# First chunk's scores in a buffer of their own for odd batches, side pieces at fixed places, router work one pair earlier

**Profiler page.** One profiled execution on the slowest core, in us unless ns is written; L12 is line 12 of the kernel. 1 busy time (PEld: TensorE's weight loads), 2 busy tenths in 40 slices (PEclk: granted clock), 3 DMA queues, 4 the chain that ended last, 5 costly groups with the idle time before them and its releaser, 6 DMA issues. The chain is left out here.

```text
span 1730.1 us, 25245 instructions
## 1 busy us (share of the span) xinstructions
PE 1549.0 (90%) x7555; PEld 1089.3 (63%) x7555; DVE 1131.5 (65%) x1868; ACT 895.3 (52%) x1279; POOL 809.9 (47%) x414
## 2 busy tenths in 40 slices
PE   6876898999989898989998989898999999898897
PEld 3346666666766666666676666666666666665574
DVE  4348766767676767676767676766767676768445
ACT  4235665555555555555565556565555555554111
POOL 2003555555454545455555555555555454554610
PEclk9998999999999999999999999999999999998798
DMA  5000000000000000000000000000000000000000
GB/s 161 13 18 1 1 36 36 37 36 36 36 36 36 36 36 36 36 33 27 31 27 31 29 35 36 36 36 36 36 36 36 36 36 36 37 18 0 1 1 22
DMA packets 15059, 54.92 MB, mean 32 GB/s; under 512 B 919, under 2 KB 6122, under 8 KB 15022
## 3 DMA queue, kind: packets, MB, share of 16 engines
q1 hardware_dynamic: 15022, 54.46, 8.3%
HBM read 53.54 MB, written 0.92 MB: 31 GB/s over the span
## 5 line engine op out<-in xcount | busy, mean ns | idle before, releaser
L453 POOL TENSOR_TENSOR arena<-arena 125x896 f32<-125x896 f32 x128 | 269.6, 2106 | 669.8 <-ACT arena L993 663.9
L1264 DVE TENSOR_TENSOR arena<-arena,ps 125x896 f32<-125x896 f32 x352 | 380.4, 1081 | 188.4 <-PE ps L703 116.9
L453 POOL TENSOR_TENSOR arena<-arena,ring 125x896 f32<-125x896 f32 x192 | 426.3, 2220 | 17.0 <-POOL arena L453 0.5
L703 PE MATMUL ps<-q_hi,ctxT_hi 128*125 128x448 f32 x768 | 348.1, 453 | 48.8 <-ACT arena L987 47.3
L987 ACT ACTIVATE ring<-ps 125x896 f32<-125x896 f32 x192 | 176.3, 918 | 401.8 <-PE ps L737 207.5
L737 PE MATMUL ps<-ring,ctx_nat 125*128 125x448 f32 x768 | 327.2, 546 | 0.0
L703 PE MATMUL ps<-q_hi,ctxT_lo 128*125 128x448 f32 x768 | 281.6, 367 | 0.0
L703 PE MATMUL ps<-q_lo,ctxT_hi 128*125 128x448 f32 x768 | 281.4, 366 | 0.0
L737 PE MATMUL ps<-arena,ctx_nat 125*128 125x448 f32 x640 | 271.2, 547 | 3.4 <-ACT arena L993 1.1
L703 PEld LDWEIGHTS ps<-q_hi,ctxT_hi 128*125 128x125 f32 x768 | 143.4, 187 | 112.0 <-ACT arena L987 72.5
L1278 DVE TENSOR_TENSOR ring<-ring,ps 125x896 f32<-125x896 f32 x192 | 201.5, 1077 | 0.0
(11 more groups left out here) (194 smaller groups left out, 1771.2 us busy)
## 6 DMA issues: line engine op xcount, KB each, us to landing
ctx_raw<-in_ctx_dram SPq DMA_DIRECT2D x32, 750.0 KB
ctx_nat<-in_ctx_dram SPq DMA_DIRECT2D x32, 750.0 KB
w_sb<-in_L_ffn_W_dram SPq DMA_DIRECT2D x1, 1024.0 KB
resid<-in_x_dram SPq DMA_DIRECT2D x1, 896.0 KB, 5.7
out_dram<-ctx_raw SPq DMA_DIRECT2D x4, 224.0 KB, 2.5
ctx_raw<-in_L_xattn_WQ_dram SPq DMA_DIRECT2D x1, 512.0 KB
w_sb<-in_L_xattn_WK_dram SPq DMA_DIRECT2D x1, 512.0 KB
w_sb<-in_L_xattn_WV_dram SPq DMA_DIRECT2D x1, 512.0 KB
```

The lines of the kernel that those rows point to most:

```text
L453: g.tensor_tensor(summed, chunk[0] if j == 1 else summed, chunk[j], ALU.add).then_inc(s["prob_added"], 1)
L703: m = mm(score_ps[j % 2][:, half, :], cx[k][:, rows], q[k][:, cols], start=(n == 0), stop=(n == 2))
L1264: v.tensor_tensor(run_max, ring[0] if j == 1 else run_max, score_ps[j % 2], ALU.max).then_inc(s["maxed"], 1)
```

**Timings so far.**

| what | before |
|---|---|
| time, median of 3 runs | 1734.18 us (1728.21 to 1737.29) |
| the profiled execution's own time | 1731.82 us |
| its span | 1730.1 us |
| granted TensorE clock, mean | 0.975 of full speed |
| TensorE matmul busy | 1549.0 us (90%) |
| VectorE busy | 1131.5 us (65%) |
| ScalarE busy | 895.3 us (52%) |
| GpSimd busy | 809.9 us (47%) |

**Reference program.**

```
x = x + self_attention(layernorm(x))            # an LSTM sets Gaussian windows; first 200 us
# cross attention, Q = layernorm(x), K = V = ctx_1024:
q = (Q @ WQ).reshape(N, ql, HEADS, DK)
k = (K @ WK).reshape(N, kl, HEADS, DK)
v = (V @ WV).reshape(N, kl, HEADS, DV)
compat = jnp.einsum('nqhk,nlhk->nhql', q, k) / math.sqrt(DK)
weights = jax.nn.softmax(compat, axis=3)
attn = jnp.einsum('nhqk,nkhv->nqhv', weights, v).reshape(N, ql, HEADS * DV)
x = x + (attn @ WO + bO)
# feed-forward, on layernorm(x):
expert_idx = jnp.argmax(x @ W_router, axis=-1)
h = jax.nn.gelu(jnp.einsum('th,ehi->tei', x, W1) + b1, approximate=False)
intermediate = jnp.einsum('te,tei->ti', jax.nn.one_hot(expert_idx, E), h)
y = layer_norm(intermediate @ Wo + bo + x)      # added to x
```

**Modification.** For batches with odd number, chunk 0's scores go to `x_halves`, a buffer that only the feed-forward sublayer used, so that two batches in a row have different buffers for chunk 0; ScalarE copies chunk 0 of the next batch before the exponentials of the batch in hand, not after them, and waits for the readers of two batches ago. The side pieces get new places, mostly places 0 and 2 of a chunk, where they had places 1 and 3; ScalarE now reads a piece at place 0 ahead of its copy of the same chunk's scores, and VectorE subtracts (`late_turns`) in the same chunk's turn, not in the next one's. `query_hi` and `query_lo` come one chunk earlier. The third layer normalisation of the first 12 pairs, the tokens' turns and the logits move from the last pair to the pair before, the one-hot work to the first batch of the last pair. Of the four experts' weights, the first two are split in halves by GpSimd as before but earlier, the other two by ScalarE and VectorE beside the last batch.

```diff
--- before.py
+++ after.py
@@ -119,6 +119,11 @@
         run_max = cut(HQ, CR).rearrange("p (a b) -> p a b", a=2)
         ring.append(wo_raw[0:CR].rearrange("p f n -> p (f n)")[:, 0:HQ].rearrange("p (a b) -> p a b", a=2))
         ring += [sb(f"ring{n}", [CR, 2, HALF])[:] for n in range(len(ring), CH)]
+        first_odd = x_halves[0:CR].bitcast(F32).rearrange("p (a b) -> p a b", a=2)
+
+        def kept(k, j):
+
+            return first_odd if k and j == 0 else ring[j]
 
         at[0] = 0
         W = PAIRS * TOK
@@ -201,7 +206,7 @@
             "ident_r_made scored maxed copied run_turned max_found spread_ps subbed prob_done "
             "prob_added weighted u_act u_dve sums_ps recip_done projected head_added x2_done "
             "pick_e_made pick_e_sb rows_ps rows_copied logit_ps logits_read onehot_step onehot_made onehotT_ps onehotT_sb "
-            "w1_hi_done w1_lo_done b1_hi_done b1_lo_done xT_hi_done xT_lo_done mask_ps masked expert_used hid_ps hid_act "
+            "w1_hi_done w1_lo_done late_hi_done late_lo_done b1_hi_done b1_lo_done xT_hi_done xT_lo_done mask_ps masked expert_used hid_ps hid_act "
             "yT_ps yT_sb y_ps y_step y_var y_pow beta_added out_made"
         ).split()}
 
@@ -217,16 +222,17 @@
 
-        PLACES = (".... .... .... .... .... .... .t.t .t.p .p.p .p.. .... ....",
-                  ".... .... .... .... .... .... .t.t .t.q .q.q .qss ss.. ....")
-
-
-
-        LAST_PLACES = (".... .... .... .... .... .... .p.p .p.p .x.x .x.l .l.l ....",
-                       ".... .... .... .... .... .... .... .... .... .o.o .o.. ..kk")
+        PLACES = (".... .... .... .... .... .... t... t.p. t.p. ..p. ..p. ....",
+                  ".... .... .... .... .... .... t.q. t.q. t.q. s.qs s.s. ....")
+
+
+
+        LAST_PLACES = {(PAIRS - 2, 1): ".... .... .... .... .... .... t.x. txx. tl.l ls.s s.s. ....",
+                       (PAIRS - 1, 0): ".... .... .... .... .... .... p.p. p.p. ..o. o... o... ....",
+                       (PAIRS - 1, 1): ".... .... .... .... .... .... .... .... .... .... ..k. ..k."}
         PIECES = {"k": "mask", "x": "tokens", "l": "logits", "o": "onehot", "t": "turn", "s": "sums", "p": "project", "q": "query"}
 
-        POWERS_AT = (7, 8, 9)
+        POWERS_AT = (9, 10, 11)
         EARLY = 4
         SUBS_AT = {1: (4, 5), 2: (6,), 3: (7, 8), 4: (9,), 5: (10, 11)}
         EXPS_AT = {0: (2, 3), **SUBS_AT}
@@ -237,17 +243,14 @@
 
         def mask_bank(e):
 
-            pieces = sum(letter != "." for letter in LAST_PLACES[1].split("k")[0] if letter != " ")
+            pieces = sum(letter != "." for letter in LAST_PLACES[PAIRS - 1, 1].split("k")[0] if letter != " ")
             return SIDE + (pieces + e) % 2
 
         def side_work(i, k):
-            last = isinstance(i, int) and i == PAIRS - 1
             skipped = ""
-            words = LAST_PLACES[k] if last else PLACES[k]
+            words = LAST_PLACES.get((i, k), PLACES[k]) if isinstance(i, int) else PLACES[k]
             if isinstance(i, int) and i == 0:
                 skipped += "p"
-            if isinstance(i, int) and i >= PAIRS - 2:
-                skipped += "q"
             rows, count = [], dict.fromkeys(PIECES, 0)
             for slot, word in enumerate(words.split()):
                 for place, letter in enumerate(word):
@@ -434,7 +437,7 @@
 
             def expert_halves(e):
 
-                need(pool, "scored", CH * (B - 1 + e // 2))
+                need(pool, "scored", CH * (B - 1))
                 g.tensor_tensor(w1_hi[e], w1_sb[:, e, :], ones[:, None, :].to_broadcast((128, MB, 128)), ALU.mult).then_inc(s["w1_hi_done"], 1)
                 need(pool, "w1_hi_done", e + 1)
                 g.tensor_tensor(w1_lo[e], w1_sb[:, e, :], w1_hi[e].bitcast(F32), ALU.subtract).then_inc(s["w1_lo_done"], 1)
@@ -442,7 +445,7 @@
             def period(i, k):
                 b = 2 * i + k
                 summed = prob_sum[:, :, k, :]
-                chunk = [ring[j].rearrange("p a (h q) -> p (a h) q", h=HB) for j in range(CH)]
+                chunk = [kept(k, j).rearrange("p a (h q) -> p (a h) q", h=HB) for j in range(CH)]
                 for j in range(1, CH):
 
                     need(pool, "prob_done", step_count(b, j))
@@ -451,19 +454,15 @@
                     else:
                         need(pool, "prob_added", (CH - 1) * b + j - 1)
                     g.tensor_tensor(summed, chunk[0] if j == 1 else summed, chunk[j], ALU.add).then_inc(s["prob_added"], 1)
-                    if isinstance(i, int) and i == PAIRS - 1:
-                        if k == 0 and j in POWERS_AT:
-                            power(3, POWERS_AT.index(j))
-                        elif k == 1 and j == 7:
-                            pool.wait_ge(s["ffn_w_in"], 16 * 7)
-                            expert_halves(0)
-                        elif k == 1 and j == 9:
-                            expert_halves(1)
+                    if isinstance(i, int) and i == PAIRS - 2 and k == 0 and j in POWERS_AT:
+                        power(3, POWERS_AT.index(j))
+                if isinstance(i, int) and i == PAIRS - 1 and k == 0:
+                    pool.wait_ge(s["ffn_w_in"], 16 * 7)
+                    for e in range(2):
+                        expert_halves(e)
 
             sequence(pool, period)
 
-            expert_halves(2)
-            expert_halves(3)
             power(3, GROUPS - 1)
             pool.wait_ge(s["rows_copied"], 1)
             pool.wait_ge(s["ln_done"], 3 * GROUPS)
@@ -734,7 +733,7 @@
                         need(pe, f"nat_in{k}", 16 * (i + 1))
                 if half == 0 or j == 0:
                     need(pe, "prob_done", step_count(b, j, half))
-                m = mm(usum_ps[:, half, :], ctx_nat[k][:, j, :], ring[j][:, half, :], start=(j == 0), stop=(j == CH - 1))
+                m = mm(usum_ps[:, half, :], ctx_nat[k][:, j, :], kept(k, j)[:, half, :], start=(j == 0), stop=(j == CH - 1))
                 if half == 1:
                     m.then_inc(s["weighted"], 1)
 
@@ -784,7 +783,10 @@
 
                 need(pe, "masked", E * n + e + 1)
                 if n == 0:
-                    need(pe, "w1_lo_done", e + 1)
+                    if e < 2:
+                        need(pe, "w1_lo_done", e + 1)
+                    else:
+                        need(pe, "late_lo_done", e - 1)
                 for m_ in range(MB):
                     cols, o_ps = slice(m_ * 128, (m_ + 1) * 128), ps[:, m_, 0:GT]
                     if e == 0:
@@ -978,19 +980,20 @@
                 need(act, "scored", CH * (2 * (pair - 1) + k + 1))
                 a(q_hi[k][:].rearrange("p (h q) -> p h q", h=H), q_stage[:, k], ACT.Copy).then_inc(s["q_hi_done"], 1)
 
-            def keep_scores(b, j):
+            def keep_scores(b, k, j):
 
                 need(act, "scored", CH * b + j + 1)
                 need(act, "maxed", (CH - 1) * b + j if j else 0)
-                need(act, "weighted", CH * (b - 1) + j + 1)
-                need(act, "prob_added", (CH - 1) * (b - 1) + max(j, 1))
-                a(ring[j], score_ps[j % 2], ACT.Copy).then_inc(s["copied"], 1)
-
-            def exponential(b, j):
+                before = b - 1 if j else b - 2
+                need(act, "weighted", CH * before + j + 1)
+                need(act, "prob_added", (CH - 1) * before + max(j, 1))
+                a(kept(k, j), score_ps[j % 2], ACT.Copy).then_inc(s["copied"], 1)
+
+            def exponential(b, k, j):
 
                 for part in ((slice(0, 1), slice(1, 2)) if j == 0 else (slice(0, 2),)):
                     need(act, "subbed", step_count(b, j, part.stop - 1))
-                    a(ring[j][:, part], ring[j][:, part], ACT.Exp, scale=SCALE).then_inc(s["prob_done"], 1)
+                    a(kept(k, j)[:, part], kept(k, j)[:, part], ACT.Exp, scale=SCALE).then_inc(s["prob_done"], 1)
 
             copy_tokens(TOKEN_BANKS[1], 2, 0)
             for u in range(4):
@@ -1000,7 +1003,7 @@
                 copy_tokens(TOKEN_BANKS[1], 2, q)
             query_hi(0, 1)
             for j in range(CH):
-                keep_scores(0, j)
+                keep_scores(0, 0, j)
                 if 4 <= j < 8:
                     stage_query(1, j - 4, SIDE + j % 2)
 
@@ -1011,8 +1014,16 @@
                     need(act, "projected", 4 * i)
                 a(u_sum[:, 0:HB, 1 - k, :], usum_ps[:, 0, :].rearrange("p (h q) -> p h q", h=HB), ACT.Copy).then_inc(s["u_act"], 1)
 
+            def expert_hi(e):
+
+                need(act, "scored", CH * B)
+                a(w1_hi[e], w1_sb[:, e, :], ACT.Copy).then_inc(s["late_hi_done"], 1)
+
             def group_halves(n):
 
+                if n == 0:
+                    need(act, "weighted", CH * (B - 1) + 1)
+                    need(act, "prob_added", (CH - 1) * (B - 1) + 1)
                 need(act, "masked", E * n)
                 a(xT_halves[:, 0, :], xT[:, G4 * n:G4 * n + G4, :].rearrange("d k t -> d (k t)"), ACT.Copy).then_inc(s["xT_hi_done"], 1)
 
```

(89 more changed lines are left out.)

**Estimate beforehand.** The prediction took TensorE to bound the kernel in cross attention. Savings of 44, 58 and 5.8 us summed to 108 us at most; about four fifths, 84 us, gave 1650 us, between 1628 and 1692.

**Effect.** The edit saved 3.7% of the run time.

| | before | after |
|---|---|---|
| time, median of 4 runs each | 1731.66 us (1728.21 to 1737.29) | 1668.95 us (1662.01 to 1672.14) |
| ratio after to before, 95% interval | | 0.9631 [0.9608, 0.9653] |
| the profiled execution's own time, span | 1731.82, 1730.1 us | 1670.2, 1668.3 us |
| granted TensorE clock, mean | 0.975 | 0.975 |

A forecast was written before the change was run, and what follows sets the result against it.

The forecast's parts named there:

- the own buffer for chunk 0: Cross attention: a second chunk 0 buffer removes TensorE's 1.43 us wait before chunk 2's scores, 44 us in all.
- the other three waits should go as well: TensorE's waits of 1.35, 1.50 and 1.27 us at turns or projections vanish: 14 pairs x 4.12 = 58 us.
- VectorE is the next in line in chunks 1 to 5: VectorE's maximum and subtractions there limit the gain, so four fifths of 108 us count: 84 us.
- The rival: ScalarE waiting for turns at place 0 holds score banks: 118 us against 102 saved, 1750 us; chance of slower 0.05.
- The choice of the experts one pair earlier: At the end of the span, it takes away TensorE's wait of 5.8 us for the one-hot rows.

**Why the forecast time was in its range, and which of its steps failed.**

The prediction was 1650 us (1628 to 1692) from 1734; measured were 1668.95 us against 1731.66, a gain of 63 us in place of 84. Two of its terms were far off, in opposite directions, and a fifth was taken off the sum for a reason that did not occur. So that the time fell inside the range is in part luck.

**Main cause: the own buffer for chunk 0, mechanism right, size too small.** The prediction said that ScalarE's copy of the next batch's chunk 0 waits for GpSimd's first addition, and so holds TensorE's scores of chunk 2; with a buffer of its own this wait would go, 31 x 1.43 = 44 us. With the buffer alone, the old kernel fell from 1734.83 to 1675.41 us, 59 us. With all of the change but the buffer it stayed at 1727.66 us. So the buffer is nearly the whole gain. It was under-sized because 1.43 us is the idle time after the modelled end of the matmuls before. From the start of the weighing of two chunks to the start of the scores of chunk 2 it was 4.95 us before and 3.01 after, 1.94 us per batch: 31 x 1.94 = 60 us, and the run gave 59.

**The failed step: "the other three waits should go as well", 58 us.** The prediction took the new places of turns and projections, with their readers called earlier, to remove 4.12 us of waits per pair of batches. In fact TensorE's waits in batches 0 to 28 (the loop), apart from those for the copy of chunk 0, went from 57.1 us to 50.8 us only, and without the buffer a pair takes 90.65 us with the new places and the earlier queries, and 90.72 with the old order: nothing. (The prediction had put a pair at 89 us.) Half of the reason is a part of the same change that the prediction passed over. `query_hi` and `query_lo`, the split of the next pair's queries on ScalarE and VectorE, moved from chunk 6 to chunk 5, which puts `query_lo` ahead of the maximum of chunk 6 in VectorE's order. There, in the batch shown, it waits 1.88 us for ScalarE and takes 2.27 us. The maximum, the copy and the scores of chunk 8 follow late (1.68 us of waiting in one batch of a pair), and so does the low half of a turn (1.34 us in the other). With the two back in chunk 6, behind the turn, and the places kept, the kernel took 1632.8 us and a pair 84.97 us. With the buffer alone a pair takes 86.93 us. So the places as such are worth 86.93 - 84.97, some 2 us a pair, and the earlier query took them back. The other half of the 4.12 us was not to be had by these places: with the queries in chunk 6 TensorE still waits 22.0 us in the loop, 9.0 for ScalarE's staging of queries, which itself waits for `query_lo`, 7.7 at the turn of the maximum and 5.3 at turns of the context.

**"VectorE is the next in line in chunks 1 to 5": right engine, wrong reason.** The prediction took a fifth off its sum of 108 us for VectorE's load in these chunks. The buffer alone gave its whole 59 us, so nothing was taken back there, and the trace after shows VectorE idle for 0.36 us ahead of the maximum of chunk 5, waiting for TensorE. What held TensorE was the order of VectorE's work and one long instruction in it, not its pace.

**Why the instruction was long.** The subtraction for `q_lo` has both inputs in SBUF. Its 896 columns took 2.2 us with GpSimd's additions whole, and 1.09 us when those of chunks 7 to 11 were cut to one head and GpSimd stood idle beside it; a pair then took 84.65 us, 2.23 less. In the trace after, GpSimd works without a break through it:

```profile
810.03 13.75 POOL L456 TENSOR_TENSOR arena<-arena,ring 125x896 f32<-125x896 f32 x6
```

The third of these additions, and the fourth:

```profile
814.40 2.12 POOL L456 TENSOR_TENSOR arena<-arena,ring 125x896 f32<-125x896 f32 x1
816.60 2.81 POOL L456 TENSOR_TENSOR arena<-arena,ring 125x896 f32<-125x896 f32 x1
```

The third ended at 816.52, and `q_lo` (815.21 + 2.27) ended at 817.48, 0.96 us later. So it stood until the addition in progress was over. The fourth addition, begun while `q_lo` was at work, took 2.81 us in place of 2.12: it was held in its turn. The Trainium skill, page "SBUF — State Buffer", says in the section "Who interferes with whom" that a VectorE instruction with two SBUF inputs contends with a GpSimd instruction that reads SBUF, and in the section "SBUF: two separate sides" that whichever starts first has the shared ports for the whole instruction while the other stands. The trace agrees, with 2.27 us against 1.09. Before the change the median was 1.19 us beside the same additions, because `q_lo` began near the end of one:

```profile
970.83 2.11 POOL L453 TENSOR_TENSOR arena<-arena,ring 125x896 f32<-125x896 f32 x1
```

```profile
972.70 1.19 DVE L1253 TENSOR_TENSOR q_lo<-arena,q_hi 128x896 fp32r<-128x896 f32 x1 [1.82 <-ACT q_hi L979]
```

The addition ended at 972.94, `q_lo` at 973.89, 0.95 us later again. With the queries in chunk 6 after the change the median was 2.87 us: there, in one batch, `q_lo` began at 794.46, just behind the start of an addition at 794.25. How much it waits is thus set by the moment, and a change elsewhere moves it.

**The rival did not happen.** It said that ScalarE, waiting for a turn at place 0 before it copies a chunk's scores, would hold the score banks. With the turns at the same places and only the queries later, both larger waits went away (1.68 us gone, 1.34 down to 0.4).

**The end: more than the 5.8 us forecast, but not by that way.** From batch 28 on the change saves 15.6 us. The buffer alone saves 5.8 there, and the change without the buffer 6.8. The choice of the experts one pair earlier was to remove a wait of 5.8 us for the one-hot rows. At the one-hot rows TensorE still waited 3.44 us (5.76 before), and the wait at the turn of the normalised tokens grew from 5.24 to 7.08 us. In the last stretch, from the last turn of the maximum on, TensorE has less to do and a higher granted clock; before and after:

```profile
1588.47:1730.10 141.63, 122.61 (x447) 80.84 (x445) 73.02 (x156) 28.85 (x43) 43.84 (x28) 0.83 0.03 7
```

```profile
1544.05:1668.30 124.25, 111.69 (x435) 73.86 (x433) 68.34 (x148) 27.78 (x41) 34.22 (x20) 0.90 0.03 8
```

(The second column is the length, the third TensorE's busy time, the third from the end the granted clock.) Of the 17 us saved there, some is paid in the two batches before, of 53.24 and 45.63 us against 44.70 and 51.76. Without the buffer, with the rest of the change, the last stretch is 128.21 us, and with the buffer alone 141.90: so it is the moved router work, not the buffer, that shortens it. Which piece of that work does it, and how much of it is the clock, was not tried.

**The start: 5.1 us lost, of which nothing was forecast.** No work of that stretch was changed. It differs between the traces by as much: 181.56, 186.69, 182.69, 186.52, 181.88 and 183.16 us over six kernels. In the two that came late (the change, and the change without the buffer) the granted clock between 160 and 170 us was 0.83 and 0.76, in the other four 1.00. In the trace after, one long addition of GpSimd also began ahead of the first `q_lo`, which took 4.29 us, and the second came behind the addition; in the other five the first `q_lo` was ahead and only the second was held. These are single executions, and no effect of the change is claimed from them.

The spans close with this: -51.3 us in the loop, -15.6 at the end, +5.1 at the start, together -61.8 us.

**What to carry to other kernels.**

- To size a wait on the bounding engine, compare start to start with a place where the same sequence runs without it: the idle time in the profile said 1.43 us where 1.94 us were to be had, because pipelined instructions overlap again once the wait is gone.
- When a diff moves a small instruction in an in-order queue, look at what now stands behind it. Here one subtraction moved ahead of a maximum ate some 30 us of a good rearrangement. Moving it back brought 1668.95 to 1632.8 us, 31 of them in the loop and 5 in the start, where the traces of these kernels differ by as much without a change of work.
- Keep instructions of VectorE with two SBUF inputs off the path while GpSimd works without a break, or give them slack of one whole GpSimd instruction.

**What the runs showed of the hardware that was not expected.**

The subtraction with two SBUF inputs took 1.09 us without full additions of GpSimd beside it, 2.2 us or 2.87 us (medians) beside them, by where in an addition it began. It was mutual: the addition that began while the subtraction ran took 2.81 us in place of 2.12. The maxima and the subtractions of the maximum, with one input in PSUM, took 1.08 us beside the same additions. At the start of the cross attention one GpSimd addition of 2048 columns held a subtraction longer still, in the trace before:

```profile
155.14 5.42 POOL L433 TENSOR_TENSOR resid<-resid,bO_b 112x2048 f32<-112x2048 f32 x1 [1.23 <-DVE xnorm L1108]
```

It stood beside the first two `q_lo`:

```profile
155.00 1.09 DVE L1253 TENSOR_TENSOR q_lo<-arena,q_hi 128x896 fp32r<-128x896 f32 x1
157.17 4.33 DVE L1253 TENSOR_TENSOR q_lo<-arena,q_hi 128x896 fp32r<-128x896 f32 x1 [1.08 <-ACT q_hi L979]
```

The first began 0.14 us ahead of the addition and ran at full speed, and the addition took 5.42 us. In the trace after, where the same addition began ahead of both, it took 4.52. The second subtraction ended 0.94 us after the addition's end at 160.56. The four instructions of 112x128 that normalise tokens (one SBUF tensor input and two scalars) were held as well: 4.63 us together beside additions (at 1469.92 after), and 1.11 us beside a GpSimd instruction of only 112x4 (at 147.12). With the short additions the four took 1.11 us at the place of the 4.63.

```profile
147.12 1.11 DVE L1124 TENSOR_SCALAR xnorm<-resid,meanvar,rstd 112x128 f32<-112x128 f32 x4
...
1469.92 4.63 DVE L1124 TENSOR_SCALAR xnorm<-resid,meanvar,rstd 112x128 f32<-112x128 f32 x4
```
